# A decoder's linear attention: the value products of two chunks of tokens issued alternately on the two halves of TensorE's rows

## The chip, the cores and the metric

The kernel runs on all eight NeuronCores of one Trainium2 chip. Each core computes the whole network for one of the two batch rows (four cores share a row, each stores one quarter of the result). The metric is the device time of one execution, in microseconds (us), on the slowest core. The kernel before takes 140.16 us, the median of three runs (140.06 to 140.24).

## The reference, cut to what matters

The network is a decoder of two layers on `x` of 2 x 512 x 128: windowed attention, cross attention, a feed-forward block; then linear attention, cross attention, and a block of experts. The change touches the linear attention of the second layer alone (16 heads of 8 features):

```python
q = silu(x @ Wq); k = silu(x @ Wk); v = x @ Wv          # x: the normalised input, n = 512 tokens
q, k = rope(split(q)), rope(split(k)); v = split(v)     # b, 16 heads, n, 8
energy = einsum('bhnd,bhmd->bhnm', q, k) * tril(ones((n, n)))   # causal, no softmax
out = einsum('bhnm,bhmd->bhnd', energy, v)              # back to b, n, 128
gate = sigmoid(x @ Wg1 @ Wg2)
out = out * gate
out = (out - mean(out)) / sqrt(var(out) + 1e-5) * ln_w + ln_b
return out @ Wo
```

## The kernel before, in words

The 512 tokens of a row are worked on as two halves, `b` = 0 and 1, of 256 tokens each. Each half has four PSUM banks, `bank[b][0]` to `bank[b][3]`. Every engine has its own instruction stream, written out by hand as a list of calls, and the streams meet in semaphores (`wait_ge`, `then_inc`). The order on TensorE is the order of these calls. Between them stand `keep_warm` calls (L1191): matmuls of zeros that hold TensorE's clock up.

Since there is no softmax, linear attention goes by chunks of 64 tokens (`CH`), four to a half. A chunk's output is the product of its queries with the state (the sum of k times v over all earlier chunks) and the product of the causal scores inside the chunk with its values. On TensorE this is:

- `linear_products` (L1476): the scores inside each chunk, into all four banks. VectorE multiplies them with the causal mask into SBUF (`causal`, L913, four instructions for each half), and counts `lin_dve` up.
- `linear_values(b, n)` for chunk `n` (L1482): first the state product (L1493), 128 rows by 128 columns of weights with 64 columns streamed, which is missing for the very first chunk; then 16 tiles (L1497), one for each head, of 64 rows by 32 columns of weights, accumulated onto it. The odd chunks' keys lie on partitions 64 to 127, the even chunks' on 0 to 63, so an even chunk's tiles use rows 0 to 63 of the array and an odd chunk's rows 64 to 127. Even chunks write `bank[b][2]`, odd ones `bank[b][3]`. Heads 4g to 4g+3 write the 32 output partitions of group g, so that four tiles in a row go to four column groups. A float32 product shows as two matmul records in the trace.
- `transpose_gated(b)` (L1508): VectorE has multiplied the outputs with the gate (`gate_outputs`, L927, one instruction for the even chunks, which waits for `even_ps`, one for the odd chunks, which waits for `pv_ps`) and counted `lin_dve` up; two transposes turn the result back.
- Then the normalisation of the half: VectorE takes the statistics (L732, L735), ScalarE the inverse root (L416, L419), VectorE normalises (L739), TensorE transposes again (`transpose_xn`, L1198), ScalarE applies `ln_w` and `ln_b` (L533), and TensorE multiplies with `Wo` (`linear_output`, L1208).

In VectorE's stream `gate_outputs(0)` stands directly behind the four `causal` instructions of half 1; behind it the statistics and the normalisation of half 0, and only then `gate_outputs(1)`. In TensorE's stream the value products of both halves stand in one block, with `transpose_gated(0)` inside half 1's. GpSimd sums the states up (L396) and is done with both halves at 85.7 us.

Of the kernel before, what the change touches and what calls it, by code (L numbers as in the profile page):

```python
# [33 lines left out]
NC = T // P  # L34
# [3 lines left out]
WIN = 32  # L38
# [13 lines left out]
CH = 64  # L52
NCH = T // CH
# [38 lines left out]
def decoder_kernel(nc, d, out):  # L92
    with ExitStack() as ctx:
# [3 lines left out]
        def sbs(name, shape, dt=F32):  # L97
            return [sb(f"{name}{b}", shape, dt) for b in range(NB)]
# [4 lines left out]
        def sems(name):  # L103
            return [sem(f"{name}_{b}") for b in range(NB)]


        bank = [[ctx.enter_context(nc.psum_tensor(f"bank{b}{i}", [P, 512], F32)) for i in range(4)]
                for b in range(NB)]
# [6 lines left out]
        def w(key, name):  # L115
# [40 lines left out]
        qT = sbs("qT", [P, T])  # L156
# [33 lines left out]
        v_heads = [win_exp[b][:, 2:4, :].rearrange("p c (h e) -> p c h e", h=H) for b in range(NB)]  # L190
        state = sbs("state", [P, NCH, P])
        causal_p = [win_probs[b][:, :, :, :].rearrange("p g j k -> p (g j k)").rearrange("p (c h) -> p c h", c=NC) for b in range(NB)]
# [44 lines left out]
        ws_ps, wt_ps, kx_ps, even_ps = sems("ws_ps"), sems("wt_ps"), sems("kx_ps"), sems("even_ps")  # L237
# [16 lines left out]
        silu_done, tanh_done, keys_done, lin_dve, q_split, state_sum = (sems(n) for n in  # L254
            ("silu_done", "tanh_done", "keys_done", "lin_dve", "q_split", "state_sum"))
# [31 lines left out]
        def q_block(n, width):  # L287
            return slice(width * n, width * (n + 1))
# [5 lines left out]
        def state_count(b, n):  # L294

            return n + b
# [889 lines left out]
        def _(pe):  # L1186
# [9 lines left out]
            def transpose_xn(b, ln, c):  # L1196
                pe.wait_ge(xn_done[b], NC * ln + c + 1)
                mm = pe.transpose(bank[b][0][:, tok(c)], norm_target(b, ln, c), ident)  # L1198
                if c == NC - 1:
                    mm.then_inc(xnT_ps[b], 1)  # L1200
# [278 lines left out]
                        if n == NCH - 1:  # L1479
                            mm.then_inc(sc_ps[b], 1)  # L1480

            def linear_values(b, n):  # L1482

                if n == 0:
                    pe.wait_ge(lin_dve[b], CAUSAL_DVE)
                    pe.wait_ge(v_room[b], 3 + 4)
                r = slice(CH * (n % 2), CH * (n % 2) + CH)
                dst = bank[b][2 + n % 2][:, q_block(n // 2, CH)]
                before = (b, n - 1) if n else (b - 1, NCH - 1)
                if before[0] >= 0:  # L1490
                    if state_count(*before):
                        pe.wait_ge(state_sum[before[0]], state_count(*before))
                    pe.matmul(dst, state[before[0]][:, before[1], :], qT[b][:, q_block(n, CH)], start=True, stop=True)  # L1493
                for i in range(4):
                    for g in range(4):
                        h = 4 * g + i
                        mm = pe.matmul(dst[WIN * g:WIN * (g + 1), :], v_heads[b][r, n // 2, h, :],  # L1497
                                       causal_p[b][r, n // 2, CH * h:CH * (h + 1)],
                                       start=(before[0] < 0 and i == 0), stop=(i == 3), skip_group_check=True)
                if n == NCH - 2:  # L1500
                    mm.then_inc(even_ps[b], 1)
                if n == NCH - 1:
                    mm.then_inc(pv_ps[b], 1)

            def transpose_gated(b):
                pe.wait_ge(lin_dve[b], GATED_DVE)
# [259 lines left out]
            linear_products(1)  # L1766
            keep_warm(bank[0][1], 1)
            linear_values(0, 0)
            linear_values(0, 1)
            linear_values(0, 2)  # L1770
            linear_values(0, 3)
            linear_values(1, 0)
            transpose_gated(0)
            linear_values(1, 1)
            linear_values(1, 2)
            linear_values(1, 3)
            transpose_xn(0, LN_GATE, 0)
            transpose_xn(0, LN_GATE, 1)
            keep_warm(bank[1][1], 1)
# [203 lines left out]
```

## Time and profile before

| | us |
|---|---|
| median of the runs | 140.16 |
| the profiled execution | 139.86 |
| its span on the slowest core (core 4), first to last instruction | 137.9 |
| spans of the eight cores | 136.7 to 137.9 |
| TensorE busy | 131.8 (96%) |
| VectorE busy | 88.3 (64%) |
| ScalarE busy | 78.1 (57%) |
| chain that ended last, share on TensorE | 78% |
| of it L1497, the value tiles | 3.4% |

All transfers into the core are through early in the span: of its 40 equal slices, the first seven carry nearly all of the bytes. The granted TensorE clock is full in every slice. A record's start is measured; the ends of matmuls are modelled, so that records of a run overlap, and the time which a run takes on TensorE is best read from its first start to the first start of the next run.

### The profile page before, as it was taken

Reading aid. Unit: us, or ns where it says so; the run is one execution under the profiler, and the core shown is the slowest. Engines: PE = TensorE matmul, PEld = TensorE weight load, DVE = VectorE, ACT = ScalarE, POOL = GpSimd, SP = SyncE. Lnnn points to the kernel's source line nnn. Section 1 sums busy time; section 2 is a strip of 40 time slices with the busy share of each in tenths; the row PEclk is TensorE's granted clock in tenths of the full one; section 3 lists DMA queues with packets and bytes.
Section 4 is the critical chain, followed back from the end, with each engine's and each line's share of the span. In section 5 each row is a group of like instructions: output and inputs, shape, how many; then the busy total and the mean of one; then the engine's idle time right before and its main releaser. Section 6 shows DMA issues by size and latency. Waiting matters only on the chain.

```text
span 137.9 us, 3432 instructions; the slowest of 8 cores (136.7 to 137.9 us)
## 1 busy us (share of the span) xinstructions
PE 131.8 (96%) x1377; PEld 89.5 (65%) x1377; DVE 88.3 (64%) x263; ACT 78.1 (57%) x180; POOL 15.7 (11%) x47
## 2 busy tenths in 40 slices
PE   5999999999999899999999999999999999999990
PEld 2376768768665665669896854885565755559790
DVE  0619999586489994516697869647599963343240
ACT  3136059087552968796979693013574979633250
POOL 7400000000204200020200446000220000000000
PEclk9999999999999999999999999999999999999999
DMA  4999992000000000000000000000000000000000
GB/s 111 154 294 302 370 328 104 7 5 0 2 0 5 0 0 0 5 0 0 0 5 2 0 0 5 0 5 5 0 0 0 0 5 0 0 0 0 5 2 21
DMA packets 2372, 6.00 MB, mean 44 GB/s; under 512 B 411, under 2 KB 948, under 8 KB 2228
## 3 DMA queue, kind: packets, MB, share of 16 engines
q1 hardware_dynamic: 2356, 5.78, 14.0%
q8 instruction: 11, 0.18, 0.5%
q14 instruction: 5, 0.04, 0.1%
HBM read 5.71 MB, written 0.07 MB: 42 GB/s over the span
## 4 chain that ended last, share of the span: by engine, by line
PE 78%; DVE 13%; ACT 4%; issue 2%; POOL 0%; DVEq 0%; ACTq 0%; POOLq 0%
PE bank L1191 12%; PE bank L1204 8%; PE bank L1391 5%; PE bank L1412 4%; PE bank L1400 4%; DVE shift L865 4%; PE bank L1497 3%; PE bank L1369 3%; PE bank L1263 3%; PE bank L1208 3%; DVE q_stack L857 3%; PE bank L1579 3%; PE bank L1278 3%; PE bank L1198 2%; PE bank L1493 2%
## 5 line engine op out<-in xcount | busy, mean ns | idle before, releaser
L1191 PE MATMUL bank<-zeros 128*128 128x512 bf16 x81 | 24.7, 415 | 1.4 <-POOL zeros L339 1.4
L1191 PEld LDWEIGHTS bank<-zeros 128*128 128x128 bf16 x81 | 8.2, 108 | 9.5 <-issue 4.0
L865 DVE TENSOR_REDUCE shift<-bank 128x4 f32<-128x308 f32 x32 | 13.0, 469 | 0.3
L416 ACT ACTIVATE lnv<-mv,eps 128x2 f32<-128x2 f32 x14 | 4.1, 294 | 15.6 <-DVE mv L735 15.6
L368 POOL TENSOR_TENSOR X<-X,rows 128x256 f32<-128x256 f32 x6 | 4.4, 730 | 70.6 <-DVE xn L739 70.6
L1369 PE MATMUL bank<-k_stack,q_stack 128*128 128x308 f32 x32 | 10.7, 379 | 0.4 <-DVE q_stack L857 0.4
L1391 PE MATMUL bank<-q_stack,k_stack 100*103 100x256 f32 (+1 forms) x48 | 10.6, 316 | 0.5 <-DVE q_stack L871 0.3
L482 ACT ACTIVATE q_stack<-bank,pack_b 128x256 fp32r<-128x256 f32 x16 | 7.3, 474 | 5.4 <-PE bank L1204 5.4
L739 DVE TENSOR_SCALAR xn<-X,mv,rstd 128x128 f32<-128x128 f32 x20 | 6.0, 342 | 6.3 <-ACT rstd L419 6.3
L1391 PEld LDWEIGHTS bank<-q_stack,k_stack 100*103 100x103 f32 (+1 forms) x48 | 6.8, 168 | 3.5 <-ACT probs L494 1.2
L1369 PEld LDWEIGHTS bank<-k_stack,q_stack 128*128 128x128 f32 x32 | 5.8, 189 | 4.6 <-DVE q_stack L857 3.1
L732 DVE BATCH_NORM_STATS2 stats<-X 128x6 f32<-128x128 f32 x24 | 5.8, 284 | 4.3 <-DMA X<-in_x 4.0
L1204 PE MATMUL bank<-xnT_row,pack_b 128*128 128x256 f32 x32 | 8.5, 382 | 0.0
L744 DVE TENSOR_TENSOR X<-X,bank 128x256 f32<-128x256 f32 x10 | 4.2, 420 | 6.5 <-PE bank L1208 5.7
L494 ACT ACTIVATE probs<-bank,mask_col 103x512 f32<-103x512 f32 (+1 forms) x12 | 7.8, 684 | 0.8 <-PE bank L1391 0.6
L494 ACT ACTIVATE probs<-bank 103x512 f32<-103x512 f32 (+1 forms) x12 | 6.6, 593 | 1.7 <-PE bank L1391 1.7
L857 DVE SCALAR_TENSOR_TENSOR q_stack<-bank,pack_b,q_stack 32x256 fp32r<-32x256 f32 x16 | 7.2, 474 | 0.6 <-ACT q_stack L482 0.3
L429 ACT ACTIVATE xnT_row<-bank 128x256 f32<-128x256 f32 x10 | 3.9, 386 | 5.8 <-PE bank L1198 5.8
L1400 PE MATMUL bank<-probs,vx 103*32 103x256 f32 (+1 forms) x96 | 7.0, 384 | 0.0
L1412 PE MATMUL bank<-probs,pack_b 103*32 103x256 f32 (+1 forms) x96 | 6.6, 385 | 0.0
L797 DVE TENSOR_REDUCE shift_b<-bank 128x8 bf16<-128x512 f32 x8 | 5.0, 682 | 1.9 <-PE bank L1263 1.9
L1204 PEld LDWEIGHTS bank<-xnT_row,pack_b 128*128 128x128 f32 x32 | 5.5, 190 | 0.7 <-issue 0.4
(205 smaller groups left out, 270.8 us busy)
## 6 DMA issues: line engine op xcount, KB each, us to landing
pack_e<-in_pack_e SPq DMA_DIRECT2D x1, 1038.5 KB, 14.0
pack_b<-in_pack_b SPq DMA_DIRECT2D x1, 756.5 KB, 11.0
pack_b<-in_pack_b SPq DMA_DIRECT2D x1, 516.0 KB, 9.5
pack_c<-in_pack_c SPq DMA_DIRECT2D x1, 514.0 KB, 8.8
pack_d<-in_pack_d SPq DMA_DIRECT2D x1, 481.0 KB, 10.8
pack_a<-in_pack_a SPq DMA_DIRECT2D x1, 453.5 KB, 7.5
pack_a<-in_pack_a SPq DMA_DIRECT2D x1, 336.0 KB, 6.1
pack_m<-in_pack_m SPq DMA_DIRECT2D x1, 328.0 KB, 8.3
```

The lines of the kernel that those rows point to most:

```text
L482: act.activation(q_stack[b][:, g, :], bank[b][g][:, 0:T], ACT.Identity, bias=w("b", f"bq{l}")[:, g:g + 1]).then_inc(q_high[b], 1)
L494: act.activation(probs[b][0:hi - lo, 2 * p:2 * p + 2, :], halves(bank[b][1 + p % 2])[0:hi - lo], ACT.Exp, bias=mask_col[0:hi - lo, p // 2: ...
L732: dve.bn_stats(stats[b][:, c, :], norm_source(b, ln)[:, c, :]).then_inc(stats_done[b], 1)
L739: dve.tensor_scalar(norm_target(b, ln, c), norm_source(b, ln)[:, c, :], mv[b][:, c, 0:1], rstd[b][:, c:c + 1], ALU.subtract, ALU.mult).the ...
L857: dve.scalar_tensor_tensor(q_stack[b][low, g, :], bank[b][g][low, 0:T], w("b", f"bq{l}")[low, g:g + 1], q_stack[b][low, g, :].bitcast(F32) ...
L865: dve.tensor_reduce(shift[b][:, c, g, 0:GH], bank[b][g][:, 0:GK].rearrange("p (h k) -> p h k", k=S2), AX.X, ALU.max).then_inc(xa_max[b], 1)
L1191: pe.matmul(target[:, :], zeros[:, 0:P], zeros[:, :], start=True, stop=True)
L1204: return pe.matmul(target, weights, xnT[b][:, NOW], start=True, stop=True)
L1369: pe.matmul(bank[b][g][:, 0:GK], q_stack[b][:, g, tok(c)], k_stack[l][:, g, :, :], start=True, stop=True).then_inc(xa_ps[b], 1)
L1391: mm = pe.matmul(halves(bank[b][1 + p % 2])[0:hi - lo, n, :], k_stack[l][0:STACK, g, :, :].rearrange("p h s -> p (h s)")[:, lo:hi], q_stac ...
L1400: mm = pe.matmul(bank[b][3][WIN * g:WIN * (g + 1), 0:T], vx[l][0:hi - lo, r, g, :], probs[b][0:hi - lo, NG * r + g, :], start=(r == 0), st ...
L1412: mm = pe.matmul(bank[b][0][WIN * g:WIN * (g + 1), 0:T], w("b", "same_head")[0:hi - lo, WIN * r:WIN * (r + 1)], probs[b][0:hi - lo, NG * r ...
```

## The change

`linear_values(b, m)` now issues the two chunks 2m and 2m+1 of a half in one call. Both state products come first, the even chunk's and then the odd chunk's. Then the 32 tiles follow, for each head first the even chunk's tile (rows 0 to 63, `bank[b][2]`) and then the odd chunk's (rows 64 to 127, `bank[b][3]`). The very first chunk still has no state product, and its first tiles start the accumulation. `even_ps` and `pv_ps` are signalled by the last two tiles of a half's second pair. The products and their sizes are the same, 16 tiles for each chunk and seven state products in all. In TensorE's list eight calls become four, and `transpose_gated(0)` stays between the calls of half 1.

```diff
-            def linear_values(b, n):
-
-                if n == 0:
+            def linear_values(b, m):
+
+                if m == 0:
                     pe.wait_ge(lin_dve[b], CAUSAL_DVE)
                     pe.wait_ge(v_room[b], 3 + 4)
-                r = slice(CH * (n % 2), CH * (n % 2) + CH)
-                dst = bank[b][2 + n % 2][:, q_block(n // 2, CH)]
-                before = (b, n - 1) if n else (b - 1, NCH - 1)
-                if before[0] >= 0:
-                    if state_count(*before):
-                        pe.wait_ge(state_sum[before[0]], state_count(*before))
-                    pe.matmul(dst, state[before[0]][:, before[1], :], qT[b][:, q_block(n, CH)], start=True, stop=True)
+                pair = (2 * m, 2 * m + 1)
+                for n in pair:
+                    before = (b, n - 1) if n else (b - 1, NCH - 1)
+                    if before[0] >= 0:
+                        if state_count(*before):
+                            pe.wait_ge(state_sum[before[0]], state_count(*before))
+                        pe.matmul(bank[b][2 + n % 2][:, q_block(m, CH)], state[before[0]][:, before[1], :], qT[b][:, q_block(n, CH)],
+                                  start=True, stop=True)
                 for i in range(4):
                     for g in range(4):
                         h = 4 * g + i
-                        mm = pe.matmul(dst[WIN * g:WIN * (g + 1), :], v_heads[b][r, n // 2, h, :],
-                                       causal_p[b][r, n // 2, CH * h:CH * (h + 1)],
-                                       start=(before[0] < 0 and i == 0), stop=(i == 3), skip_group_check=True)
-                if n == NCH - 2:
-                    mm.then_inc(even_ps[b], 1)
-                if n == NCH - 1:
-                    mm.then_inc(pv_ps[b], 1)
+                        for n in pair:
+                            r = slice(CH * (n % 2), CH * (n % 2) + CH)
+                            mm = pe.matmul(bank[b][2 + n % 2][WIN * g:WIN * (g + 1), q_block(m, CH)], v_heads[b][r, m, h, :],
+                                           causal_p[b][r, m, CH * h:CH * (h + 1)],
+                                           start=((b, n) == (0, 0) and i == 0), stop=(i == 3), skip_group_check=True)
+                            if m == NC - 1 and i == 3 and g == 3:
+                                mm.then_inc((even_ps, pv_ps)[n % 2][b], 1)
@@
             linear_values(0, 0)
             linear_values(0, 1)
-            linear_values(0, 2)
-            linear_values(0, 3)
             linear_values(1, 0)
             transpose_gated(0)
             linear_values(1, 1)
-            linear_values(1, 2)
-            linear_values(1, 3)
```

How the order on TensorE changes, in half 0. Here `win_probs` and `win_exp` are the buffers that hold the causal scores and the values, and L1500 is the tile's line after the change. Before:

```order
L1191 MATMUL bank<-zeros 128x512 [waits zeros_set]
L1497 MATMUL bank<-win_probs,win_exp 32x64 [waits v_room_0,lin_dve_0]
L1497 MATMUL bank<-win_probs,win_exp 32x64 x15
L1493 MATMUL bank<-qT,state 128x64
L1497 MATMUL bank<-win_probs,win_exp 32x64 x16
L1493 MATMUL bank<-qT,state 128x64 [waits state_sum_0]
L1497 MATMUL bank<-win_probs,win_exp 32x64 x16
L1493 MATMUL bank<-qT,state 128x64 [waits state_sum_0]
```

The same place now:

```order
L1191 MATMUL bank<-zeros 128x512 [waits zeros_set]
L1493 MATMUL bank<-qT,state 128x64 [waits v_room_0,lin_dve_0]
L1500 MATMUL bank<-win_probs,win_exp 32x64 x32
L1493 MATMUL bank<-qT,state 128x64 [waits state_sum_0] x2
L1500 MATMUL bank<-win_probs,win_exp 32x64 x32
```

The first state product moved ahead of chunk 0's tiles, the others stand in twos, and 32 tiles now follow each other.

The order on TensorE in half 1, with the transposes of half 0's gated outputs (L1508 before, L1509 now) in it. Before:

```order
L1493 MATMUL bank<-qT,state 128x64 [waits state_sum_0,v_room_1,lin_dve_1]
L1497 MATMUL bank<-win_probs,win_exp 32x64 x16
L1508 MATMUL bank<-ident,xn 128x128 [waits lin_dve_0]
L1508 MATMUL bank<-ident,xn 128x128
L1493 MATMUL bank<-qT,state 128x64 [waits state_sum_1]
L1497 MATMUL bank<-win_probs,win_exp 32x64 x16
L1493 MATMUL bank<-qT,state 128x64 [waits state_sum_1]
L1497 MATMUL bank<-win_probs,win_exp 32x64 x16
L1493 MATMUL bank<-qT,state 128x64 [waits state_sum_1]
L1497 MATMUL bank<-win_probs,win_exp 32x64 x16
L1198 MATMUL bank<-ident,xn 128x128 [waits xn_done_0] x2
```

Now:

```order
L1493 MATMUL bank<-qT,state 128x64 [waits state_sum_0,v_room_1,lin_dve_1]
L1493 MATMUL bank<-qT,state 128x64 [waits state_sum_1]
L1500 MATMUL bank<-win_probs,win_exp 32x64 x32
L1509 MATMUL bank<-ident,xn 128x128 [waits lin_dve_0]
L1509 MATMUL bank<-ident,xn 128x128
L1493 MATMUL bank<-qT,state 128x64 [waits state_sum_1] x2
L1500 MATMUL bank<-win_probs,win_exp 32x64 x32
L1198 MATMUL bank<-ident,xn 128x128 [waits xn_done_0] x2
```

The transposes stood behind one chunk of half 1 and stand behind two now. The order on VectorE, ScalarE, GpSimd and SyncE is the same as before.

## Rows read from the trace of the kernel before

**Rows 1.** The page: busy time of each engine, share of the span, instructions.
```profile
PE 131.8 (96%) x1377; PEld 89.5 (65%) x1377; DVE 88.3 (64%) x263; ACT 78.1 (57%) x180; POOL 15.7 (11%) x47
```

**Rows 2.** The chain that ended last: start us, us, what.
```profile
90.58 0.17 PE bank L1493 x2
...
96.76 0.57 ACT oT L533
```

**Rows 3.** Timeline of TensorE: start, us, engine, line, operation, tiles, shapes, count.
```profile
85.45 0.39 PE L1191 MATMUL bank<-zeros 128*128 128x512 bf16 x1
...
86.35 0.43 PE L1493 MATMUL bank<-qT,state 128*128 128x64 f32 x2
86.72 0.65 PE L1497 MATMUL bank<-win_probs,win_exp 64*32 64x64 f32 x32
87.30 0.43 PE L1493 MATMUL bank<-qT,state 128*128 128x64 f32 x2
87.66 0.65 PE L1497 MATMUL bank<-win_probs,win_exp 64*32 64x64 f32 x32
...
90.14 0.44 PE L1508 MATMUL bank<-ident,xn 128*128 128x128 f32 x2
90.41 0.33 PE L1493 MATMUL bank<-qT,state 128*128 128x64 f32 x2
90.68 0.65 PE L1497 MATMUL bank<-win_probs,win_exp 64*32 64x64 f32 x32
...
93.15 0.44 PE L1198 MATMUL bank<-ident,xn 128*128 128x128 f32 x2
...
93.70 0.44 PE L1508 MATMUL bank<-ident,xn 128*128 128x128 f32 x2
```

**Rows 4.** One line's instructions: durations in ns (min/median/max), first and last start.
```profile
L1497 PE MATMUL bank<-win_probs,win_exp x256: 216/216/241, 85.8 to 93.0; 64*32 64x64 f32 x128
...
L1493 PE MATMUL bank<-qT,state x14: 222/275/323, 86.4 to 92.4; 128*128 128x64 f32 x14
...
L1287 PE MATMUL bank<-win_probs,v_win x128: 269/269/293, 26.9 to 34.7; 64*32 64x128 f32 x128
```

**Rows 5.** Other tiled runs, timeline; then L1287 alone by stretches (busy, records under way).
```profile
24.97 2.01 PE L1263 MATMUL bank<-kT_row,q_win 32*128 32x64 f32 x64
26.91 1.16 PE L1287 MATMUL bank<-win_probs,v_win 64*32 64x128 f32 x64
28.00 0.39 PE L1271 MATMUL bank<-shift_b,pack_m 128*128 128x512 bf16 x1
...
79.05 0.72 PE L1462 MATMUL bank<-v_tok,o_tok 64*128 64x128 f32 x8
...
27.00:27.11 0.11, 0.11 (x16) 0.11 (x24) 1.00 0.00 0
...
27.22:27.33 0.11, 0.11 (x29) 0.11 (x9) 1.00 0.00 0
```

**Rows 6.** Timeline of VectorE, idle time before in brackets; last, L739 by line.
```profile
85.58 2.48 DVE L913 TENSOR_TENSOR win_probs<-bank,pack_d 128x512 f32<-128x512 f32 x4 [0.29 <-PE bank L1476]
...
89.40 0.29 DVE L927 SCALAR_TENSOR_TENSOR xn<-oT,bank 128x128 f32<-128x128 f32 x1 [0.66 <-PE bank L1497]
90.61 0.49 DVE L732 BATCH_NORM_STATS2 stats<-bank 128x6 f32<-128x128 f32 x2 [0.93 <-PE bank L1508]
...
91.99 0.73 DVE L739 TENSOR_SCALAR xn<-bank,mv,rstd 128x128 f32<-128x128 f32 x2 [0.60 <-ACT rstd L419]
92.64 0.28 DVE L927 SCALAR_TENSOR_TENSOR xn<-oT,bank 128x128 f32<-128x128 f32 x1
93.36 0.29 DVE L927 SCALAR_TENSOR_TENSOR xn<-oT,bank 128x128 f32<-128x128 f32 x1 [0.44 <-PE bank L1497]
...
L739 DVE TENSOR_SCALAR xn<-bank,mv,rstd 128x128 f32<-128x128 f32 x4 | 1.5, 406 | 0.7 <-ACT rstd L419 0.6
```

**Rows 7.** Busy time by stretch: us, then PE, PEld, DVE, ACT, POOL, PEclk, DMA, GB/s.
```profile
103.60:107.00 3.40, 3.06 (x14) 2.00 (x13) 3.34 (x9) 1.65 (x4) 0.00 (x0) 1.00 0.00 0
```

## The prediction

> **What bounds the kernel now.** I read first the busy line of the page: TensorE is busy for 96% of the span of 137.9 us [rows 1]. Busy is not the same as bounding: the warm-up matmuls count as busy too. So I read the chain that ended last next, in order of time, and then the timeline of TensorE and VectorE from 85 to 98 us, where the changed function runs. From 85.5 to 93.7 us the chain lies on TensorE alone: in this stretch TensorE has no gap and every other engine waits for it. VectorE's gate multiplications L927 wait 0.66 and 0.44 us for the tiles of L1497 [rows 6]. Behind it this turns round: at 96.76 the chain passes through ScalarE [rows 2], and from 93.7 on TensorE waits for normalisation steps, with warm-up matmuls in the gaps.
>
> The changed stretch is very regular [rows 3]. A chunk's 16 value products are 32 matmul records (each float32 product runs as two), which take 0.58 us (86.72 to 87.30); the state product behind takes 0.36 us (87.30 to 87.66). A period is 0.94 us, and there are eight chunks, seven with a state product.
>
> Inside the 0.58 us: one record is 0.22 us long, so that the 32 starts lie over 0.65 - 0.22 = 0.43 us, 14 ns apart [rows 3, 4]. They use four column tiles, all on the same half of the rows, so one tile gets a record every 4 x 14 = 56 ns. From the last start to the state product 0.15 us pass: the array empties before its layout changes.
>
> **What two row halves could do.** The window attention's values, L1287, are the nearest row: 64x32 tiles too, 64 records, but the row half changes after every four tiles, and 128 columns stream instead of 64. They take 1.09 us (26.91 to 28.00); one is 0.27 us long, so the starts lie over 1.16 - 0.27 = 0.89 us, 14 ns apart again [rows 4, 5]. That is twice the columns at the same pace, so eight tiles ran at once, each with a record in 113 ns. The linear states, L1462, show the same: eight records of 128 columns, four on each row half, in 0.72 us in all [rows 5], 0.45 us from first start to last, where one after the other they would take 7 x 0.113 = 0.79. Streaming sets the pace of a tile, and tiles on the other rows run beside it.
>
> Call X the time of a pair's 64 records up to the next change of layout. At best each of eight tiles gets its eight records 56 ns apart, the starts lie over 0.43 us as in one chunk today, and X = 0.58. At worst the pace stays 14 ns a record: 63 x 0.014 + 0.15 = 1.03; the length of L1287 itself, 1.09, lies next to that. I take X = 0.75, nearer to the low end, because both rows of two-half tiles show real overlap. The 0.17 us above the low end are for the supply of instructions: in L1287 the weight loads in flight fall from 24 to 9 in the fourth tenth of a microsecond after the start [rows 5], so the front runs out of work that it had queued while TensorE waited. There the streams are long enough to hide this; at half the length they would not be.
>
> In the Trainium skill, TensorE: Matmul & The Clock Gate, section "Back-to-back issue gap", the start-to-start distance of matmuls has a floor of about 25 ns however few columns they have. By it 64 records would take 1.6 us and the change could gain nothing from overlap. The rows have 14 ns between records on different tiles, so here the measurement decides: such a floor can hold within a tile, not across tiles.
>
> **The sum, on TensorE.** Times are those of the profiled execution.
> - The second of two state products in a row: today one of seven stands behind work in its own layout, the two transposes of L1508, and there the chain gives it 0.17 us [rows 2]; the others pay 0.36. I take 0.22, since a whole float32 product stands ahead of it and not a transpose, and keep 0.17 as the low end. A pair then costs X + 0.36 + 0.22 = X + 0.58, where two periods cost 1.88.
> - First pair: the state product now comes ahead of chunk 0's tiles. The warm-up matmul starts at 85.45 and streams 0.22 us, so the state product starts at 85.67; its second record comes 0.10 later, an estimate (between 0.33 - 0.28 = 0.05 at 90.41 and 0.43 - 0.28 = 0.15 at 86.35), and the tiles 0.37 - 0.15 = 0.22 behind that (86.35 to 86.72), so at 85.98 [rows 3, 4].
> - Second pair: tiles from 85.98 + X + 0.58 = 87.31, done at 88.06.
> - Half 1's first product waits for the causal products of half 1 on VectorE. Those are the four of L913 that end at 85.58 + 2.48 = 88.06 [rows 6]; with 0.05 us for the signal TensorE goes on at 88.11. This wait is hidden today (TensorE comes to it three periods behind the 86.35 of the first state product, near 89.2 [rows 3]) and is what is late next: any X below 0.77 gains nothing before this point. Behind the waiting product stand only the other products of half 1, and their reader L927 of half 1 is far off.
> - Third pair: tiles at 88.11 + 0.58 = 88.69, done at 89.44. There stands the transpose of half 0's gated outputs, 90.14 before: 0.70 us earlier. It moved behind 32 products of half 1, from behind 16, and it waits for both L927 of half 0. These now get their signals together near 88.2 and end near 88.9, so TensorE does not wait.
> - Fourth pair: transposes, two state products and tiles, 89.44 + 0.54 + 0.22 = 90.20 to 90.95. Next on TensorE are the transposes of the normalised half 0, at 93.15 today. But their operand comes from a chain that starts with the gated transpose: L732 at 90.61, L739 at 91.99, 1.85 us after it [rows 3, 6]. One L739 takes 0.41 us [rows 6]; they can start at 89.44 + 1.85 + 0.41 + 0.05 = 91.75. TensorE, 2.2 us ahead of today by then, stands still for 0.8 of them.
> - Half 1's L927: the first starts 92.64 - 90.14 = 2.50 us behind the gated transpose, at 91.94. The second L927 waited 0.44 us for TensorE and no longer does; it follows at 92.23, and with the 0.34 us from 93.36 to 93.70 half 1's gated transpose starts at 92.57 instead of 93.70 [rows 3, 6].
>
> So the chain behind starts 1.13 us earlier: 0.70 from the third pair and 0.43 from the wait at 93.36. From there on everything hangs on data (the transposes at 93.70, the affine copy at 96.76 [rows 2]), no transfer is still due, and the warm-up matmuls keep their number, so I carry the 1.13 us to the end. The profiled execution took 139.86 us, 0.30 below the median of 140.16. 140.16 - 1.13 = 139.03.
>
> The removed semaphore steps and the order of VectorE, ScalarE and GpSimd cost nothing: their queues hold the same rows.
>
> **Ends.** X = 0.58 brings the gated transpose to 89.27 and the gain to 1.30, 138.9 us; with a second state product at 0.17 us, 138.8. X = 1.03 removes the wait for VectorE: the gated transpose comes at 85.98 + 3 x 1.03 + 2 x 0.58 = 90.23, even 0.09 later than today, and only the 0.43 us remain: 0.34, 139.8 us. X = 1.09: 0.16, 140.0 us.
>
> **Rivals.**
> 1. The pace of a record is the bound, not the streams (X 1.03 to 1.09). For it: 14 ns appears both with 64 and with 128 columns. Against it: then four-tile rounds and eight-tile rounds would have agreed by chance. 139.8 to 140.0 us.
> 2. The gain shrinks behind the stretch: the hole on TensorE ends later than I have it, or a wait in the cross attention, where VectorE is the chain, takes some back. About half: 139.5 us.
> 3. Alternation costs. The other long run in which every product changes its row group is the window scores, L1263: 64 records in 26.91 - 24.97 = 1.94 us, 28 to 30 ns each [rows 5]. It has whole 128-column weights, which speaks against it as a model. If the pair ran like it, X = 1.94, the gated transpose would come at 85.98 + 5.82 + 1.16 = 92.96, and the end 2.4 us later: 142.5 us. It decides from X = 1.14 on, a pace of 16 ns instead of 14.
> 4. The 0.8 us hole on TensorE lowers its clock. From 103.6 to 107.0 TensorE is busy 3.06 of 3.40 us with clock 1.00 [rows 7]; the new stretch would be emptier. If the five microseconds behind it ran at 1.2 GHz, the 3.9 us of matmuls there would double: 142 us or more.
>
> **How the numbers follow.** The forecast 138.7 to 139.4 has 0.70, rival 1 0.13, rival 2 0.08, rival 3 0.06, rival 4 0.03. The range 138.6 to 140.0 takes in the first three and leaves out the two slower ones and a little below. A difference of 0.2% (0.28 us) is what timing can tell from none: the forecast, rival 2 and half of rival 1 are faster by more, 0.84; the other half of rival 1 is no change, 0.07; rivals 3 and 4 are slower, 0.09.
>
> **What would show it.** The 64 records of a pair in 0.6 to 0.9 us up to the next L1493; a wait of TensorE for L913 near 88.1 if X is below 0.77; the gated transpose of half 0 near 89.4; a TensorE gap of some 0.8 us ahead of the transposes L1198 that ends with L739; no more wait of L927 for TensorE in half 1. I am wrong if the 64 records take over 1.1 us, if the gap is absent, or if the clock falls.

## The result, and the profile after

The changed kernel takes 139.45 us, the median of four runs (139.2 to 139.5), beside 140.2 us for the kernel before (140.06 to 140.3). The ratio is 0.9947, with a 95% interval of 0.9932 to 0.9962: about 0.75 us faster. The forecast was 139.03, 1.13 us faster. The range held the result and the direction was right, but a third of the forecast gain is missing, and 139.45 lies just above the 138.7 to 139.4 to which the forecast gave most of its chance. Ratios, here and below, leave out executions in which a core lost clock or that took over 1.5% longer than the kernel's fastest.

The profiled execution took 139.44 us, its slowest core 137.5. Spans of single cores scatter by over a microsecond (136.3 to 137.5 here, 136.7 to 137.9 before), because the start of the kernel scatters. A better ruler lies inside the span: from the first record of half 1's score products (L1476, just ahead of the changed stretch) to the first record of the last products (L1604 before, L1605 after). In the kernel before it is 84.40 to 133.50 in core 4, 49.10 us, and 49.10 or 49.11 in every core. After, it is between 48.09 and 48.59, median 48.34: 0.76 us less, which is the timed gain, and now it differs by core. I call it the ruler from here on, and count times inside the stretch from its start. Below, a ruler without a core is the median of the eight. The expectations count to the last of the last products, which makes 0.88 us more: their 49.99 is the ruler's 49.10.

The timeline of TensorE in the changed kernel, core 3 (start, us, what, count; idle time before in brackets), to be held against [rows 3]:

```profile
84.99 1.12 PE L1476 MATMUL bank<-probs,kT_row 32*64 32x256 f32 x32
...
86.53 0.86 PE L1500 MATMUL bank<-win_probs,win_exp 64*32 64x64 f32 x64
87.32 0.66 PE L1493 MATMUL bank<-qT,state 128*128 128x64 f32 x4
87.91 0.82 PE L1500 MATMUL bank<-win_probs,win_exp 64*32 64x64 f32 x61
88.93 0.30 PE L1500 MATMUL bank<-win_probs,win_exp 64*32 64x64 f32 x3 [0.20 <-issue]
89.16 0.66 PE L1493 MATMUL bank<-qT,state 128*128 128x64 f32 x4
89.75 0.86 PE L1500 MATMUL bank<-win_probs,win_exp 64*32 64x64 f32 x64
90.54 0.44 PE L1509 MATMUL bank<-ident,xn 128*128 128x128 f32 x2
90.81 0.56 PE L1493 MATMUL bank<-qT,state 128*128 128x64 f32 x4
91.30 0.74 PE L1500 MATMUL bank<-win_probs,win_exp 64*32 64x64 f32 x51
92.48 0.34 PE L1500 MATMUL bank<-win_probs,win_exp 64*32 64x64 f32 x13 [0.44 <-issue]
92.86 0.65 PE L1198 MATMUL bank<-ident,xn 128*128 128x128 f32 x2
...
93.57 0.44 PE L1509 MATMUL bank<-ident,xn 128*128 128x128 f32 x2
...
133.41 1.16 PE L1605 MATMUL bank<-pack_e,mid 128*128 128x128 f32 x8
```

Pairs one and three run as forecast: 0.79 us from the first tile to the next layout (86.53 to 87.32, 89.75 to 90.54), for the 0.75 that I took. Two state products in a row cost 0.59 us (87.32 to 87.91), for 0.58. Pairs two and four do not: each breaks off, behind its 61st and its 51st record, and TensorE stands still with nothing to wait for. The view calls that "issue". From the last start before the break to the next one it is 0.41 us in pair two and 0.66 us in pair four. The breaks stand behind the same two records in all eight cores; their lengths are 0.13 to 0.14 us or 0.40 to 0.41 in pair two, 0.66 or 0.93 in pair four.

The same core on VectorE, to be held against [rows 6]:

```profile
89.25 0.48 DVE L927 SCALAR_TENSOR_TENSOR xn<-oT,bank 128x128 f32<-128x128 f32 x2 [0.60 <-PE bank L1500]
91.01 0.50 DVE L732 BATCH_NORM_STATS2 stats<-bank 128x6 f32<-128x128 f32 x2 [1.28 <-PE bank L1509]
...
92.40 0.73 DVE L739 TENSOR_SCALAR xn<-bank,mv,rstd 128x128 f32<-128x128 f32 x2 [0.60 <-ACT rstd L419]
93.04 0.48 DVE L927 SCALAR_TENSOR_TENSOR xn<-oT,bank 128x128 f32<-128x128 f32 x2
```

Half 1's two L927 now follow L739 without a wait, as forecast; the 0.44 us of the kernel before are gone.

**What the breaks are.** Between the two breaks lie 3 + 4 + 64 + 2 + 4 + 51 = 128 records. The page's table of DMA queues (packets, MB, share) has in both kernels eleven packets of kind "instruction" on queue 8, 0.18 MB in all, some 16 KB each:

```profile
q8 instruction: 11, 0.18, 0.5%
```

TensorE has 1377 pairs of weight load and matmul: a packet for some 128 pairs. In the table by stretches (columns as in [rows 7]), such a packet shows in the last column, as 16 GB/s over a stretch of one microsecond, which is 16 KB, between stretches at 0. The kernel before, core 4, has one between 85.5 and 86.5, one between 89.5 and 90.5, one between 93.2 and 94.2:

```profile
85.50:86.50 1.00, 1.00 (x37) 0.68 (x35) 0.93 (x2) 0.00 (x0) 0.18 (x1) 1.00 0.07 16
86.50:89.50 3.00, 3.00 (x104) 2.50 (x104) 1.95 (x5) 0.00 (x0) 0.00 (x0) 1.00 0.00 0
89.50:90.50 1.00, 1.00 (x38) 0.86 (x36) 0.18 (x1) 0.00 (x0) 0.00 (x0) 1.00 0.06 16
90.50:93.20 2.70, 2.70 (x104) 2.22 (x102) 1.67 (x7) 0.50 (x2) 0.00 (x0) 1.00 0.00 0
93.20:94.20 1.00, 1.00 (x9) 0.48 (x6) 0.31 (x2) 0.51 (x1) 0.00 (x0) 1.00 0.06 16
```

The changed kernel, core 3, has one about a microsecond behind the end of each break (88.93 and 92.48):

```profile
88.10:89.60 1.50, 1.30 (x68) 1.06 (x51) 0.90 (x3) 0.00 (x0) 0.00 (x0) 1.00 0.00 0
89.60:90.60 1.00, 1.00 (x67) 0.84 (x67) 0.13 (x1) 0.00 (x0) 0.00 (x0) 1.00 0.06 16
90.60:93.20 2.60, 2.11 (x73) 1.54 (x73) 1.55 (x7) 0.50 (x2) 0.00 (x0) 1.00 0.00 0
93.20:94.40 1.20, 1.19 (x6) 0.57 (x7) 0.67 (x4) 0.57 (x1) 0.00 (x0) 1.00 0.05 14
```

So the theory to test: TensorE's instructions come in blocks of 128 pairs. The next block is asked for when the front, as the prediction calls what takes up TensorE's instructions ahead of the array, takes up the one before it, and is there some 3.5 to 3.8 us later (the breaks of one core end 3.5 to 3.8 us apart, as 88.93 and 92.48 here). The kernel before had 34 records in 0.945 us, that is 128 in 3.56 us: it already ran at the rate of this supply, and was never late only because each block had been asked for ahead. The rival theory: something at these two places holds the tiles up.

### The profile page after: what moved, and what is told of

The parts are those of the page before. It is cut to its first block, busy times and chain, and to the rows that moved or that the text cites. A ratio compares the mean times of both kernels' runs of the same rounds, so it can differ in the third digit from the quotient of the medians.

```text
span 137.5 us, 3432 instructions; the slowest of 8 cores (136.3 to 137.5 us)
## 1 busy us (share of the span) xinstructions
PE 131.1 (95%) x1377; PEld 88.5 (64%) x1377; DVE 88.3 (64%) x263; ACT 78.3 (57%) x180; POOL 15.7 (11%) x47
## 4 chain that ended last, share of the span: by engine, by line
PE 78%; DVE 13%; ACT 4%; issue 3%; POOL 0%; DVEq 0%; ACTq 0%; POOLq 0%
PE bank L1191 12%; PE bank L1204 8%; PE bank L1391 5%; PE bank L1412 4%; PE bank L1400 4%; DVE shift L865 4%; PE bank L1369 3%; PE bank L1208 3%; PE bank L1263 3%; DVE q_stack L857 3%; PE bank L1500 3%; PE bank L1580 3%; PE bank L1278 3%; PE bank L1198 2%; PE bank L1287 2%
## 5 line engine op out<-in xcount | busy, mean ns | idle before, releaser
L1191 PE MATMUL bank<-zeros 128*128 128x512 bf16 x81 | 25.2, 423 | 1.4 <-POOL zeros L339 1.4
L739 DVE TENSOR_SCALAR xn<-X,mv,rstd 128x128 f32<-128x128 f32 x20 | 6.0, 355 | 7.1 <-ACT rstd L419 7.0
```

Of the source, the lines that this page charges most:

```text
L739: dve.tensor_scalar(norm_target(b, ln, c), norm_source(b, ln)[:, c, :], mv[b][:, c, 0:1], rstd[b][:, c:c + 1], ALU.subtract, ALU.mult).the ...
L1191: pe.matmul(target[:, :], zeros[:, 0:P], zeros[:, :], start=True, stop=True)
```

## The experiments

The times below are medians with the ratio to the kernel before, run beside it on the same chip. The filler kernels change nothing but the number of instructions ahead of the stretch, by small matmuls of zeros in the warm-up at the very start (42 in this one):

```diff
-WARM_START = 8
+WARM_START = 7
...
                 keep_warm(bank[0][0], WARM_START)
+                for j in range(43):
+                    pe.matmul(bank[0][0][32 * (j % 4):32 * (j % 4) + 32, 0:32], zeros[:, 0:32], zeros[:, 0:32], start=True, stop=True)
```

**Moving the boundaries by 35 records** (36 small matmuls for one warm-up matmul).

> The changed kernel with 35 more matmul records at the very start: one warm-up matmul less, 36 small ones of zeros (32 columns) in its place, which cost no time there. Theory A (TensorE's instructions arrive in blocks of 128 record pairs; a block is usable about 3.6 us after the one before it was begun): the boundaries that fell behind record 61 of the second pair and behind record 51 of the fourth move 35 records forward, to record 26 of the second pair and record 16 of the fourth. There the block has been asked for early enough: all four pairs take 0.79 us, no gap without a releaser, and the time falls by a further 0.3 to 0.4 us, to 139.0 to 139.15. Rival B (the gaps belong to the tiles, the banks or a semaphore at those places): gaps stay behind records 61 and 51, the time stays at 139.45.

Measured: 139.55 us, ratio 0.9953 (0.9935 to 0.997). Both breaks moved by exactly 35 records, behind record 26 of pair two and record 16 of pair four; only in one core pair two had none. The rival theory falls with this, since the breaks went with the number of instructions and not with the tiles. The time did not fall: the breaks were 0.15 to 0.54 us in pair two and 0.88 to 1.17 us in pair four, ruler 48.43. My expectation had the block asked for too early; the run with 42 records shows why. The timeline of core 4:

```profile
87.96 1.01 PE L1502 MATMUL bank<-win_probs,win_exp 64*32 64x64 f32 x64
...
91.04 0.34 PE L1502 MATMUL bank<-win_probs,win_exp 64*32 64x64 f32 x16
92.33 0.72 PE L1502 MATMUL bank<-win_probs,win_exp 64*32 64x64 f32 x48 [0.95 <-issue]
```

**By 64 records.**

> The same with 64 records more (65 small matmuls for one warm-up matmul). Theory A: the boundaries fall between the first and second pair and behind record 57 of the third pair; the block behind it is asked for near the end of the first pair, so a gap of about 1.2 us stands in the third pair, ahead of the gated transpose of half 0; pairs two and four take 0.79 us. The gated transpose comes about 0.9 us later than in shift35, and the time is 139.8 to 140.2, no better than the kernel before. Rival B: as the changed kernel, 139.45, gaps where they were.

Measured: ratio 1.0014 (0.9994 to 1.0035); the profiled execution took 140.08 us. Six of the twelve executions are not in this ratio: they took 142.9 to 147.3 us, with one or two cores at a mean clock of 0.98 to 0.99. Pairs one, two and four run through; the only break stands behind record 57 of pair three, 0.33 to 0.92 us long instead of the 1.2 us expected, where every core has it, and the gated transposes of half 0 come behind it. Core 7:

```profile
89.78 0.79 PE L1502 MATMUL bank<-win_probs,win_exp 64*32 64x64 f32 x57
90.97 0.31 PE L1502 MATMUL bank<-win_probs,win_exp 64*32 64x64 f32 x7 [0.40 <-issue]
91.21 0.44 PE L1511 MATMUL bank<-ident,xn 128*128 128x128 f32 x2
```

The ruler is 48.55, 0.2 us longer than in the changed kernel. The timed loss is larger than that, about 0.9 us between the ratios (0.6 between the two profiled executions), and I have no term for the rest; only the place of the break and its direction are shown.

**By 42 records.**

> As shift35, with 42 records more instead of 35. In shift35 the boundary ahead of the first pair stood two records before half 1's score products, which wait for VectorE, so the block behind it was asked for only when that wait ended. Theory A, as corrected by that run: with 42 the boundary lies nine records earlier, ahead of the wait, the block is asked for over 2 us earlier, and the gap inside the second pair (now it would stand behind record 19) is gone altogether: second pair 0.80 us. The fourth pair may keep a gap behind record 9 of up to 0.2 us. Time 139.0 to 139.2. Rival: the gap is only a fixed price of crossing a boundary in a fast run; then it stands behind record 19 with 0.15 to 0.5 us as in shift35, and the time is 139.5.

Measured: 138.98 us, ratio 0.9928 (0.9907 to 0.9949). Seven records more than in shift35 and the break of pair two is gone in every core; at record 9 of pair four 0 to 0.27 us are left, in time before the normalised half 0. The ruler is 47.93 us, 47.91 to 47.95 in all cores: 1.17 us less than before, and the scatter between the cores is gone with the breaks. This is the kernel that the prediction described. Core 0:

```profile
87.96 0.86 PE L1502 MATMUL bank<-win_probs,win_exp 64*32 64x64 f32 x64
88.76 0.66 PE L1495 MATMUL bank<-qT,state 128*128 128x64 f32 x4
89.35 0.86 PE L1502 MATMUL bank<-win_probs,win_exp 64*32 64x64 f32 x64
90.14 0.44 PE L1511 MATMUL bank<-ident,xn 128*128 128x128 f32 x2
...
90.90 1.14 PE L1502 MATMUL bank<-win_probs,win_exp 64*32 64x64 f32 x64
92.46 0.65 PE L1200 MATMUL bank<-ident,xn 128*128 128x128 f32 x2 [0.42 <-DVE xn L739]
```

The gap ahead of the last row is now the one forecast: TensorE waits for L739 and not for instructions.

Why seven records more did it shows in the packets. By the count of records, the block that ends behind record 26 of pair two in shift35 begins behind the first of half 1's 32 score records (32 + 1 + 2 + 64 + 4 + 26 = 129); in shift42 it begins six records ahead of them, among the warm-up matmuls. (The expectation of shift42 has these places three records further ahead.) The score products wait for VectorE's L906, which ends 0.31 us ahead of the ruler's start in every core. In shift35 the packet of the block that follows starts 0.74 to 0.97 us behind the ruler's start, in shift42 1.91 to 2.14 us ahead of it. In shift35, core 4, L906 and the stretches without and with the packet:

```profile
84.12 0.61 DVE L906 TENSOR_TENSOR state<-bank,pack_d 128x256 f32<-128x256 f32 x2
83.00:84.00 1.00, 1.00 (x9) 0.61 (x8) 1.00 (x2) 0.98 (x2) 0.84 (x3) 1.00 0.00 0
85.50:86.50 1.00, 1.00 (x30) 0.56 (x11) 0.71 (x2) 0.00 (x0) 0.76 (x2) 1.00 0.07 16
```

In shift42, core 0:

```profile
82.80:83.80 1.00, 1.00 (x16) 0.72 (x9) 0.88 (x2) 0.98 (x3) 0.84 (x3) 1.00 0.07 16
85.50:86.50 1.00, 1.00 (x30) 0.56 (x11) 0.71 (x2) 0.00 (x0) 0.77 (x2) 1.00 0.00 0
```

So in shift35 the request stood behind the wait for VectorE, and the packet came 1.05 to 1.28 us behind L906's end, about as far as the packets of the changed kernel behind the ends of its breaks (1.0 to 1.5 us). In shift42 it stood ahead of the wait.

**The controls: the kernel before with 35 and 42 records more.**

> The kernel before with the same 35 records at the start, as the control of shift35. Theory A: 128 records take 3.6 to 4.2 us there, so the supply hardly ever binds, and moving the boundaries changes nothing: 140.1 to 140.3, the chunks 0.58 us each, the time from the last score products to the expert block's last products 49.99 us as before. If the filler by itself is worth something at the start of the kernel, both this and shift35 show it.

> The control of shift42: the kernel before with the same 42 records more at the start. If the filler gives nothing by itself, 140.1 to 140.2 and the chunks 0.58 us each, with 49.99 us from half 1's score products to the last product. If the filler at the start is itself part of shift42's gain, this is below 139.9.

Neither has a ratio: in five of the six executions of each, one or two cores had a mean clock of 0.96, and the time was 142.9 to 143.7 us. The one left of each took 140.48 and 140.9 us, beside 140.1 and 140.25 for the kernel before. So by time the filler gives the kernel before nothing. In the profiled executions the clock was 1.2 GHz (0.50 of full speed) in one core, from about 89.5 to 99.7 us. TensorE had been busy without a gap before it fell; core 4 with 35:

```profile
85.00:89.00 4.00, 4.00 (x145) 3.14 (x137) 2.77 (x5) 0.00 (x0) 0.31 (x1) 1.00 0.02 4
90.00:99.00 9.00, 9.00 (x124) 6.84 (x118) 3.67 (x15) 1.56 (x5) 0.00 (x0) 0.50 0.01 2
```

None of the 40 executions of the unchanged kernel beside them shows a single core like this, so it comes with these kernels; why the filler brings it is open. The changed kernel with 42 records has it in none of ten executions.

What the filler does inside the stretch is read from the cores that kept their clock. There the chunks take 0.58 us and the ruler is 49.10 to 49.12 us in five cores with 35, and 49.09 to 49.13 in seven with 42. Core 3 with 42:

```profile
88.75 0.65 PE L1499 MATMUL bank<-win_probs,win_exp 64*32 64x64 f32 x32
89.33 0.43 PE L1495 MATMUL bank<-qT,state 128*128 128x64 f32 x2
```

With 35, one more core has 49.16 and one 49.38; this last has a break of 0.20 us in its third chunk, again behind the 129th record from the ruler's start. So the filler itself gives nothing behind the point where the ruler starts, and the 1.17 us of shift42 lie within the ruler.

**The tiles chunk by chunk, without and with the filler.**

```diff
-                for i in range(4):
-                    for g in range(4):
-                        h = 4 * g + i
-                        for n in pair:
-                            r = slice(CH * (n % 2), CH * (n % 2) + CH)
+                for n in pair:
+                    r = slice(CH * (n % 2), CH * (n % 2) + CH)
+                    for i in range(4):
+                        for g in range(4):
+                            h = 4 * g + i
```

> The changed kernel, both state products first, but the two chunks' tiles one after the other and not alternately (all 16 of rows 0 to 63, then all 16 of rows 64 to 127). If the alternation is what makes the 64 records quicker, the starts of a pair go back to 14 ns a record, 0.88 us from first to last and 1.03 us up to the next layout; the gain left is what the state products in twos give, 0.37 us for each pair, and the time is 139.7 to 140.0. If TensorE takes ready tiles of the other row half ahead of their turn, it stays below 0.9 us for a pair and the time is that of the changed kernel, 139.4.

Measured: 139.52 us, ratio 0.9965 (0.9951 to 0.998); a pair takes 0.92 us, less than the 1.03 of my first case, since the odd chunk's first tiles start beside the even chunk's last ones. The ruler is 48.42: the alternation is worth at most 0.08 us here, which is less than the cores differ among themselves; a pair is 0.13 us shorter with it but breaks off longer.

> The tiles of a pair in turn (both state products first, then chunk by chunk), with the 42 records more at the start, so that no block of instructions is late. What the alternation itself is worth shows against shift42: a pair takes 0.92 us here and 0.79 there. Two pairs stand ahead of half 1's wait for the mask products, a third ahead of the gated transposes of half 0, so these come 0.3 to 0.4 us later than in shift42, and the last product too: 49.15 to 49.25 us behind half 1's score products against 48.82. Time 139.3 to 139.4. If the alternation is worth nothing once the blocks are in time, both are at 139.0.

Measured: 139.4 us, ratio 0.9939 (0.9924 to 0.9954), no break, ruler 48.33. Against shift42 the alternation is worth 48.33 - 47.93 = 0.40 us once the instructions are in time. This rests on the ruler, where the cores of each run agree within 0.04 us; the intervals of the two ratios overlap. Of the 1.17 us, the other 0.77 are what grouping two chunks gives: state products in twos, 32 tiles in a row, and the shorter wait at L927. In the changed kernel itself nearly all of the gain, 49.10 - 48.42 = 0.68 of 0.76 us, is theirs: what the change is named for gave about a tenth of it or nothing.

**The gated transposes earlier**, between the state products and the tiles of half 1's first pair.

```diff
-            def linear_values(b, m):
+            def linear_values(b, m, between=None):
...
+                if between is not None:
+                    between()
                 for i in range(4):
...
-            linear_values(1, 0)
-            transpose_gated(0)
+            linear_values(1, 0, lambda: transpose_gated(0))
```

> The changed kernel, with the transposes of half 0's gated outputs issued between the two state products and the tiles of half 1's first pair, not behind these tiles. They then start when VectorE's two gate multiplications are done, about 4.45 us behind the start of half 1's score products (5.26 to 5.54 in the changed kernel). The normalisation chain behind them starts 0.8 us earlier; TensorE's tiles come 0.3 to 0.5 us later, which the gap ahead of the transposes of the normalised half 0 takes up, and the blocks of instructions have more time. Last product 48.7 us behind that start, against 49.2: time 138.9. If instead the chain is bound by the supply of instructions alone, the time stays at 139.4.

Measured: 139.44 us, ratio 0.9958 (0.9942 to 0.9974). The transposes come 4.64 us behind the ruler's start instead of 5.40 (medians), but the breaks stay behind records 61 and 51, the second 0.42 to 0.97 us long, and half 1's outputs end with the fourth pair: its gated transposes come at 8.49 against 8.53, the ruler is 48.31. So the gain that was expected is absent and the supply of instructions sets the time, as the last sentence of the expectation has it. The blocks are up to 4.1 us apart here, and up to 4.0 in shift35.

> Both: the early gated transposes and 42 records at the start. Without a gap in the second pair, the outputs of half 0 are ready 0.1 to 0.4 us earlier, the gated transposes start at 4.45 us on every core, and nothing waits for instructions: 138.6 to 138.8, the best of all.

Measured: 138.69 us, ratio 0.9895 (0.9879 to 0.9911), the fastest of all and 1.5 us below the kernel before. Its transposes come at 4.40 us, the breaks are gone but for one of 0.07 us in one core, and the ruler is 47.45. Core 0:

```profile
88.84 0.66 PE L1495 MATMUL bank<-qT,state 128*128 128x64 f32 x4
89.53 0.44 PE L1513 MATMUL bank<-ident,xn 128*128 128x128 f32 x2
89.90 0.86 PE L1504 MATMUL bank<-win_probs,win_exp 64*32 64x64 f32 x64
...
91.27 0.86 PE L1504 MATMUL bank<-win_probs,win_exp 64*32 64x64 f32 x64
92.06 0.44 PE L1200 MATMUL bank<-ident,xn 128*128 128x128 f32 x2
```

TensorE comes to the normalised half 0 when it is ready; the gap of shift42 is filled. The same move that gave nothing under the late blocks gives 0.48 us of the ruler without them (0.3 us between the medians of the times).

## Why the prediction was right, and where it was not

| step, counted from the ruler's start | forecast | after | with 42 records more |
|---|---|---|---|
| first tiles | 1.58 | 1.54 | 1.54 |
| X, pairs one and three | 0.75 | 0.79 | 0.79 |
| X, pair two | 0.75 | 0.96 to 1.25 | 0.80 |
| half 0's gated transposes (before: 5.74) | 5.04 | 5.26 to 5.54 | 5.09 |
| from these to half 1's | 3.13 | 3.03 to 3.24 | 3.03 |
| half 1's gated transposes (before: 9.30) | 8.17 | 8.28 to 8.78 | 8.12 |
| ruler shortened by | 1.13 | 0.76 | 1.17 |

- **The pair's 64 records.** Right within 0.04 us. The eight tiles run side by side, and the pair is slower than the streams alone would make it. The 0.17 us for a front that runs dry fit the trace: the first 32 records start within 0.24 us, the other 32 take 0.38 us more. No run varies this by itself. The floor of about 25 ns from start to start, which the prediction quotes from the Trainium skill, TensorE: Matmul & The Clock Gate, section "Back-to-back issue gap", does not hold between different tiles here either: 64 records started within 0.64 us, 10 ns apart.
- **State products in twos, the first tiles.** Right within 0.01 and 0.04 us.
- **The wait for L913.** Right in mechanism: with the blocks in time, pair two ends 3.71 us behind the ruler's start, the moment at which L913's result was forecast to be there, and little is lost. In the changed kernel the break hides it. That the two meet to 0.01 us is chance.
- **The third pair, "done at 89.44", 0.70 us earlier.** This is the step that failed. I carried pair two at 0.75 us, and it took 0.96 to 1.25. I had seen that the supply of instructions matters and priced it as 0.17 us inside each pair, for a queue that runs dry; the larger price is the next block's, which depends on the number of instructions in several microseconds and not on the pair. The gated transposes came 0.20 to 0.48 us earlier instead of 0.70.
- **The 0.8 us gap of TensorE ahead of L1198.** By the prediction's own sign, a gap that ends with L739, this is a miss: in the changed kernel there is no such gap. TensorE stood still inside pair four instead, for instructions, and that this took 0.66 or 0.93 us, close to 0.8, is chance. In the three cores with 0.93 us the pair's last tiles came too late for L927, which started 0.84 us behind L739's start instead of 0.64 (core 0 beside core 3), and half 1's gated transposes came a further 0.2 us later. Only with the filler is it the wait for L739 that I described, 0.42 us long.
- **The wait at 93.36 that goes, and the chain behind.** Right: between the two gated transposes 3.13 us were forecast, and everything behind shifted in full.
- **Rivals.** None of the four was this one. Rival 2, "the gain shrinks", named the hole and the cross attention as its places; the place was neither. Its size, half the gain, was nearer to the result than the forecast was. The alternation cost nothing (rival 3), and no core's clock fell in the stretch (rival 4).

The trace of before had the warning, though not the limit: in core 4, packets of instructions 4.2 and 3.5 us apart in the stretch, where all others of this queue lie 4.5 us or more apart, and 128 records every 3.56 us. Issuing 64 + 4 records in 1.38 us instead of 1.89 asks for 128 in 2.6 us, which the supply did not give.

## What to carry to other kernels

Where small matmuls make a stretch of TensorE faster, count its instructions against the packets of kind "instruction": in these runs no stretch ran for long below the time that the next block took, 3.5 to 4.1 us for 128 weight load and matmul pairs. An idle time put down to "issue" in the middle of one line's records, behind the same record in every core, is a late block; moving the boundary by a few dozen small instructions far ahead settles it and can win the loss back: 0.4 us here with 42 records. It is a tool for finding the cause before it is a gain: 35 records gave nothing, 64 lost 0.9 us, and in the kernel before 35 and 42 cost a core its clock in most executions. What decided here was whether a boundary stood ahead of a wait or behind it. And a change of two parts is worth splitting: the grouping of two chunks gave nearly the whole gain, the alternation only became worth 0.40 us once the blocks were in time.

## What the runs showed of the hardware that I had not expected

- TensorE's instructions came in blocks of 128 pairs, and the ends of the breaks lay 3.5 to 3.8 us apart in the changed kernel. The length of a break differed by core, in steps of about 0.27 us (0.13 and 0.40; 0.66 and 0.93); why is open.
- When a block is asked for depends on how far the front has come, not on what the array does: in the changed kernel the packet starts 1.23 to 1.33 us behind the ruler's start, while the first record of the block then taken up runs at 1.54. Seven filler records more, from 35 to 42, moved a packet by 2.7 to 3.1 us and took away a break of 0.15 to 0.54 us. That the front stands still at the wait for L906 is read from the packets of these two runs.
- Two kernels that differ from the one before only by 35 or 42 small matmuls at the start had one or two cores at a mean clock of 0.96 in ten of twelve executions; the cause is open.
- Tiles on one row half started beside unfinished tiles of the other also where the program does not alternate: a pair in turn took 0.92 us and not 1.03.
